# Layer 2's unit-norm attention with transposed scores: the exponential writes the weights of the value matmuls

**Profiler page.** The page is one execution under the profiler, slowest core; times in us unless marked ns, Lnnn a source line. Parts: engine busy times, 40 slices in busy tenths (PEclk is TensorE's granted clock), DMA queues, the critical chain, the costliest instruction groups (busy, mean ns, idle before and its releaser), DMA issues.

```text
span 1133.2 us, 14761 instructions
## 1 busy us (share of the span) xinstructions
PE 718.2 (63%) x4950; PEld 411.0 (36%) x4950; DVE 765.2 (68%) x2766; ACT 342.3 (30%) x582; POOL 494.7 (44%) x353
## 2 busy tenths in 40 slices
PE   6874564784558745952234317778796668877785
PEld 3351231331325513531112214444453446434653
DVE  6756765347769579579999993576675665456643
ACT  2332122231215202431111114333352345234541
POOL 3653623003056017466454331465654981386411
PEclk9876876795769857995655556897896899888988
DMA  9000000000000030000000000000000000000000
GB/s 333 1 1 0 1 1 0 1 0 1 0 1 2 1 134 1 1 1 1 1 1 1 1 0 1 1 1 2 1 1 1 1 1 1 1 1 1 1 1 19
DMA packets 6442, 14.64 MB, mean 13 GB/s; under 512 B 224, under 2 KB 5472, under 8 KB 5600
## 3 DMA queue, kind: packets, MB, share of 16 engines
q1 hardware_dynamic: 6368, 13.71, 3.4%
HBM read 13.19 MB, written 0.52 MB: 12 GB/s over the span
## 4 chain that ended last, share of the span: by engine, by line
DVE 42%; PE 37%; issue 8%; ACT 7%; POOL 5%; DMA 0%; DVEq 0%; POOLq 0%; ACTq 0%
DVE scratch L1647 9%; PE psum L260 7%; DVE best L1640 6%; PE psum L327 5%; PE psum L341 3%; PE psum L353 3%; PE psum L2157 2%; DVE keys L312 2%; DVE prob L2056 2%; DVE top L435 2%; POOL rstd L230 2%; DVE xn L212 2%; DVE bn L205 1%; PE psum L1955 1%; PE psum L368 1%
## 5 line engine op out<-in xcount | busy, mean ns | idle before, releaser
L341 PE MATMUL psum<-w_c,prob 128*128 128x128 f32 x416 | 80.1, 330 | 144.9 <-POOL prob L1668 107.2
L228 POOL TENSOR_SCALAR var_eps<-mv 128x2 f32<-128x2 f32 x60 | 14.4, 239 | 289.1 <-DVE mv L207 289.0
L327 PE MATMUL psum<-keys,qT 128*64 128x512 f32 x384 | 121.5, 730 | 23.0 <-POOL keys L312 14.5
L341 PEld LDWEIGHTS psum<-w_c,prob 128*128 128x128 f32 x416 | 54.2, 165 | 190.1 <-POOL prob L1668 108.7
L524 ACT ACTIVATE prob<-prob 128x512 f32<-128x512 f32 (+1 forms) x72 | 48.2, 679 | 159.1 <-POOL prob L1665 73.3
L312 POOL TENSOR_TENSOR keys<-kcT,w_c 128x1792 f32<-128x1792 f32 (+1 forms) x24 | 79.8, 3326 | 22.2 <-PE psum L327 20.3
L543 ACT COPY probT<-psum 128x512 f32<-128x512 f32 x96 | 55.9, 585 | 107.8 <-PE psum L341 107.4
L1647 DVE MATCH_REPLACE8 scratch<-best,scratch 128x64 f32<-128x64 f32 x384 | 75.8, 256 | 0.0
L312 POOL TENSOR_TENSOR keys<-kT,w_c 128x1280 f32<-128x1280 f32 x24 | 59.3, 2477 | 32.6 <-ACT kT L243 12.2
L238 PE MATMUL psum<-w_c,xn 128*128 128x128 f32 x72 | 26.3, 450 | 70.6 <-DVE xn L212 69.8
L212 DVE TENSOR_SCALAR xn<-x_res,mv,rstd 128x128 f32<-128x128 f32 x96 | 46.6, 544 | 19.3 <-POOL rstd L230 19.3
(11 more groups left out here) (353 smaller groups left out, 1875.5 us busy)
## 6 DMA issues: line engine op xcount, KB each, us to landing
w_early<-in SPq DMA_DIRECT2D x1, 3698.0 KB, 12.5
w_early<-in_0f SPq DMA_DIRECT2D x1, 1745.0 KB, 12.1
w<-in SPq DMA_DIRECT2D x1, 1353.5 KB, 17.3
w_early<-in SPq DMA_DIRECT2D x1, 1220.0 KB, 14.5
w<-in SPq DMA_DIRECT2D x1, 1155.0 KB, 21.4
w_early<-in_0x SPq DMA_DIRECT2D x1, 1116.5 KB, 10.0
keys<-in_ctx SPq DMA_DIRECT2D x2, 512.0 KB, 7.9
x_res<-in_x SPq DMA_DIRECT2D x1, 512.0 KB, 4.2
```

The source lines that it names most:

```text
L327: mm = nc.tensor.matmul(mem[64 * b:64 * b + 64, 512 * g:512 * g + 512], a["q"][:, t * P + 64 * b:t * P + 64 * b + 64], keys[t % 2][:, 8 * ...
L341: mm = nc.tensor.transpose(mem[:, p * P:(p + 1) * P], prob[t % 2][:, p * P:(p + 1) * P], W("ident"))
```

**Timings so far.**

- timed runs: 1125.85, 1129.35, 1131.47 us; median 1129.35
- span of the profiled execution: 1133.2 us (a run of its own, its time not among the three)
- busy over the whole span: TensorE 718.2 us (63%), VectorE 765.2 (68%), ScalarE 342.3 (30%), GpSimd 494.7 (44%)
- chain that ended last, by engine: VectorE 42%, TensorE 37%, issue 8%, ScalarE 7%, GpSimd 5%
- layer 2's unit-norm exponentials (L522): 16, median 615 ns, the first at 439.9 us, the last at 482.3 us

**Computes.**

```python
def _L2_attn_ref(x, Wqkv, Wo, bo):                  # x: normed, (16, 64, 128)
    qkv = x @ Wqkv
    q, k, v = jnp.split(qkv, 3, axis=-1)
    ...                                             # each to (b, t, 16, 8)
    q, k = apply_rope(q), apply_rope(k)
    q = q / jnp.sqrt(jnp.sum(q * q, axis=-1, keepdims=True) + 1e-06)
    k = k / jnp.sqrt(jnp.sum(k * k, axis=-1, keepdims=True) + 1e-06)
    attn = jnp.einsum('bthd,bshd->bhts', q, k) / math.sqrt(HD)
    attn = jax.nn.softmax(attn, axis=-1)
    out = jnp.einsum('bhts,bshd->bthd', attn, v).reshape(b, t, d)
    return out @ Wo + bo
```

**Modification.** For this attention alone, queries take the part of keys: the queries are spread, and a block of keys is stationary while the spread queries stream. The scores come out as (key, query), key positions on the partitions: the even heads on partitions 0 to 63, the odd ones on 64 to 127, and the two halves are now the two sequences, each with all 16 heads. ScalarE's exponential writes straight to `probT`; the transposes and their copies are gone for this stage. The two small transposes ahead of the loop change places: queries first, copied by ScalarE, then keys, copied by VectorE.

```diff
-                a["k_ready"](eng, t // 4)
+                a["q_ready" if a["kind"] == "unit" else "k_ready"](eng, t // 4)
...
-            kt = a["k"][:, t * P:(t + 1) * P].rearrange("p (o k) -> p o k", o=1).broadcast_to([P, hi - lo, P])
+            spread_src = a["q"] if a["kind"] == "unit" else a["k"]
+            kt = spread_src[:, t * P:(t + 1) * P].rearrange("p (o k) -> p o k", o=1).broadcast_to([P, hi - lo, P])
...
-                a["q_ready"](pe, t // 4)
+                a["k_ready" if a["kind"] == "unit" else "q_ready"](pe, t // 4)
             if g == 0:
                 pe.wait_ge(sem["keys_pool"], at(n, "keys_pool", t + 1))
                 fill(pe, f"{n}.s{t}", fulls=2, reads=a["parts"])
-            if g == 1 and a["kind"] != "topk":
+            if a["kind"] != "topk" and g == (0 if a["kind"] == "unit" else 1):
                 pe.wait_ge(sem["keys_dve"], at(n, "keys_dve", t + 1))
             mem = memory(f"{n}.s{t}")
+            if a["kind"] == "unit":
+                wide = keys[t % 2].rearrange("p (a h) k -> p h a k", h=2)
+                for h in range(2):
+                    mm = nc.tensor.matmul(mem[64 * h:64 * h + 64, 512 * g:512 * g + 512],
+                                          a["k"][:, t * P + 64 * g:t * P + 64 * g + 64],
+                                          wide[:, h, :, 64 * g:64 * g + 64], start=True, stop=True)
+                mm.then_inc(full(f"{n}.s{t}"), 1)
+                return
...
-            wait_read(pe, f"{n}.t{t}")
+            unit = a["kind"] == "unit"
+            wait_read(pe, f"{n}.s{t}" if unit else f"{n}.t{t}")
...
+                    col = 512 * b + 64 * p if unit else p * P + 64 * b
                     mm = nc.tensor.matmul(mem[64 * b:64 * b + 64, w * p:w * p + w],
-                                          probT[t % 2][:, p * P + 64 * b:p * P + 64 * b + 64],
+                                          probT[t % 2][:, col:col + 64],
                                           a["v"][:, 2 * t + b, p, :], start=True, stop=True)
...
-                if t < T:
+                if t < T and a["kind"] != "unit":
                     transposes_tensor(pe, a, t, 0)
...
-                if t < T:
+                if t < T and a["kind"] != "unit":
                     transposes_tensor(pe, a, t, 1)
...
                 if t >= 2:
-                    wait_full(act, f"{n}.t{t - 2}", g)
+                    wait_full(act, f"{n}.o{t - 2}")
                 mem = wait_full(act, f"{n}.s{t}", g)
-                nc.scalar.activation(prob[t % 2][:, cols], mem[:, cols], ACT.Exp, scale=a["scale"]).then_inc(read(f"{n}.s{t}"), 1)
+                nc.scalar.activation(probT[t % 2][:, cols], mem[:, cols], ACT.Exp, scale=a["scale"]).then_inc(read(f"{n}.s{t}"), 1)
...
-                    for g in range(2):
+                    for g in range(2) if a["kind"] != "unit" else ():
...
-            for part, c in (("k", 1), ("q", 0)):
+            for part, c in (("q", 0), ("k", 1)):
```

More of the change, by code:

```diff
@@ L538, in attention_scalar @@
                         values_copy(act, a["n"] + ".v", a["v"], 0)
-                    if t >= 2:
+                    if t >= 2 and a["kind"] != "unit":
                         wait_full(act, f"{n}.o{t - 2}")
-                    for g in range(2):
+                    for g in range(2) if a["kind"] != "unit" else ():
                         mem = wait_full(act, f"{n}.t{t}", g)
@@ L584, in attention @@
                 a["less_done"] = lambda eng, t, g: eng.wait_ge(sem["less"], at(n, "less", 2 * t + g + 1))
-            if kind == "unit":
-                a["prob_ready"] = lambda eng, t, g: wait_read(eng, f"{n}.s{t}", g)
-            else:
+            if kind != "unit":
                 a["prob_ready"] = lambda eng, t, g: eng.wait_ge(sem["exp"], at(n, "exp", 2 * t + g + 1))
@@ L1461, in unit_copy_scalar @@
         def unit_copy_scalar(act, half):
-            mem = wait_full(act, f"l2a.k{half}")
-            nc.scalar.copy(kT[:, 512 * half:512 * half + 512], mem).then_inc(read(f"l2a.k{half}"), 1)
+            mem = wait_full(act, f"l2a.q{half}")
+            nc.scalar.copy(qT[:, 512 * half:512 * half + 512], mem).then_inc(read(f"l2a.q{half}"), 1)
         def unit_copy_vector(dve, half):
-            mem = wait_full(dve, f"l2a.q{half}")
-            nc.vector.tensor_copy(qT[:, 512 * half:512 * half + 512], mem).then_inc(read(f"l2a.q{half}"), 1)
+            mem = wait_full(dve, f"l2a.k{half}")
+            nc.vector.tensor_copy(kT[:, 512 * half:512 * half + 512], mem).then_inc(read(f"l2a.k{half}"), 1)
         def unit_vector(dve, half):
```

**After the run.** Change in run time: +0.40%.

The changed kernel takes 1135.51 us (median of 20 runs, 1130.22 to 1139.63) against 1130.39 us before in the same comparison: a ratio of 1.0040, 95% interval 1.0023 to 1.0056. It is slower by 5.1 us. The profiled execution took 1133.41 us, its span is 1131.6 us.

What follows compares the result with a forecast made beforehand. The prediction took the loop through VectorE's normalising and spread to bound the stage's step at 4.73 us, with TensorE partly idle. Terms of -0.2, +0.8 and -2.9 summed to -2.3 us, giving 1127 us, range 1121 to 1133.

Steps and rivals of the forecast that it cites:

- The step will not follow, since VectorE is on the loop: Steady loop: first scores wait for VectorE's spread, so a step stays 4.73 us though TensorE's work falls to about 3.58.
- Four steps give back 0.2 us: Steady loop: four steps of 4.73 us in place of 4.76 save some 0.2 us in all.
- its other side: Steady loop: idle time lowers TensorE's clock, four steps cost 10 us, about 1137 us; slower by over 0.5% given 0.11.
- 0.8 us lost at the start: Stage start: first scores wait for VectorE's first spread, from 437.93 to 439.64; of that 1.7 us, 0.8 is charged.
- 2.9 us saved in the drain: Stage end, last tile's first scores to last value matmuls: about 7.7 us without transposes and copies, in place of 10.56.

Runs made afterwards that it cites:

- the hole ahead of the loop filled: The changed kernel with twelve unread identity transposes in TensorE's queue just ahead of the second half's two small transposes; 1142.75 us against 1130.9, ratio 1.0098.
- The early wait in the first two tiles alone: The kernel before, with the first half of scores also waiting for VectorE's spread, in tiles 0 and 1 only; 1139.48 us against 1130.9, ratio 1.0057.
- the early wait in all tiles: The kernel before, with each tile's first half of scores also waiting for VectorE's spread, transposes and copies kept; 1136.96 us against 1131.9, ratio 1.0039.
- in the others: The kernel before, with the first half of scores also waiting for VectorE's spread, in tiles 2 to 7 only; 1135.14 us against 1130.9, ratio 1.0035.
- the reordered change with fillers: The changed kernel with VectorE's spread moved ahead and eight unread identity transposes per tile replacing the attention transposes; 1132.03 us against 1131.19, ratio 1.0020.

**Why the prediction was wrong.**

The prediction was 1127 us, a gain of 2.3 us; the kernel took 1135.51 us against 1130.39, a ratio of 1.0040, outside the range of 1121 to 1133. That the ratio still lies within 0.5% of 1, to which the prediction gave 0.71, is no credit to its mechanism: it lies on the other side.

**The main cause.** The change takes 1.18 us of TensorE's work out of each tile, but it lets a tile's first scores wait for VectorE's share of the spread, which VectorE issues after it has normalised the tile whose value matmuls stand in the same step. That puts VectorE on the loop, and what holds VectorE up now holds TensorE up: the three steps from tile 4's first scores to tile 7's took 7.14, 6.49 and 5.28 us where they were 4.76. In the first, VectorE's spread took 2.84 us in place of 0.92 and TensorE stood idle for 3.00 us; in the second, TensorE's granted clock was 0.53. With VectorE's spread alone moved ahead of that work, the changed kernel took 1124.2 us, ratio 0.9925 (0.9899 to 0.9951), with steps of 3.74 to 4.00 us; its spread was stretched too, to 2.84 and 2.59 us, but TensorE no longer waited for it. The wait thus costs the change 1.15% of the time, 11 to 13 us, all of its gain and more. Of the 9.0 us between the two profiles 8.3 lie where the order moved, between VectorE's chain that brings tiles 4 to 7 to unit length (the unit-length chain) and the next stage's selection: 43.8 us for 52.1. Two more runs bear it out. That order in the kernel before gave nothing (1.0052), so the gain needs the change; and with eight idle transposes per tile added to the reordered kernel it was gone (1.0020), so it needs TensorE's shorter step.

**"The step will not follow, since VectorE is on the loop": right.** The wait, its place and its size without the clock were as said: 4.73 us were forecast for a step at full clock, with TensorE idle for 1.1 us, and the last step, at a clock of 0.93, took 5.28 us with 1.09 us of idle time ahead of the scores.

**"Four steps give back 0.2 us": the step that failed.** The forecast put VectorE's spread at its 0.92 us, counted 1.1 us of idle time per step as free and kept the clock at 1.00. The three steps took 18.9 us in place of 14.3, by two things.

First, the spread took 2.84 us in the first of these steps, since GpSimd's spread had begun 0.3 us ahead of it: that step took 7.14 us at a clock of 0.95, and a hole of 3.00 us stood in TensorE's queue. The forecast had no term for this. That the stretch alone makes the step so long is seen with the hole ahead of the loop filled, where the same step took 6.81 us at full clock. On this, the Trainium skill (SBUF — State Buffer, "Reading the diagram") says that a VectorE instruction with two SBUF inputs and a GpSimd one that reads SBUF need the same pair of ports, and that whichever starts first holds it for the whole instruction. The trace agrees: VectorE's spread ended 0.81 us after GpSimd's, close to its time when alone (0.93 us).

Second, behind that hole the clock fell: the next scores took 1.57 and 1.96 us for 1.08, and the step 6.49 us at a clock of 0.53. The prediction had named this as its other side, a step of 7.2 us at 1.2 GHz and a time of about 1137 us, and gave it 0.11; but only this one of the steps went that way, and the time came near 1137 by other terms too, so the nearness is partly luck. With the hole ahead of the loop filled, two steps in a row ran at 0.50, took 6.9 us, and the ratio was 1.0098. In them TensorE was busy for 6.7 of the 6.9 us, so holes are not what kept the clock down there; what did is not shown.

**"0.8 us lost at the start": mis-sized, and of another kind.** VectorE's second unit-length chain came no later: from the first squares of the stage to its end it took 36.5 us, 36.8 before. But TensorE waited 2.94 us ahead of the small transposes behind it (1.05 before) and began the loop at half its clock: from the chain's end to tile 4's first scores 7.7 us in place of 5.5, at a granted clock of 0.50 with TensorE busy nearly throughout (7.70 us of 7.76). Its clock had been low ahead of that wait already (scores of 1.98 and 1.95 us). So had that of the kernel before, but there the attention's transposes kept TensorE at work, and the clock was back at their end (four of them took 1.12 us, the next four 0.79, the small transposes 1.27). The early wait in the first two tiles alone, on the kernel before, led to the same start by another way: its scores ran as one dense burst, the clock was up while nothing waited for TensorE (1.08 us a half), and TensorE then stood idle for 4.2 us just before something did; small transposes of 1.97 us, and a ratio of 1.0057.

**"2.9 us saved in the drain": half of it.** From the last tile's first scores to the end of the last value matmuls 9.0 us in place of 10.56; 7.7 were forecast. The clock was 1.00 here. Of the last 3.2 us the last value matmuls are 1.07; ahead of them in TensorE's queue stand head transposes, which waited 0.97 us for VectorE's residual, and an output projection, which waited 0.41 us for ScalarE's copy. The forecast does not say how its 7.7 us came about, so which of these it had left out stays open.

**What was left out.** Behind the drain the clock was low again (0.71 for 1.00), and the way to the selection took 2.5 us more. Together the terms come to 2.2 us lost at the start, 4.6 in the steps, 1.6 saved in the drain and 2.5 lost behind it, 7.8 us with rounding, where the forecast had a saving of 2.3.

**What stays open.** The size of the loss, 0.4%, is not the loop's alone. Four small edits of the kernel before (the early wait in all tiles, in the first two, in the others, and the other order), all of which leave the later steps at 4.76 to 4.9 us, cost it 0.35 to 0.57%. In the one profile of the kernel before, the clock stayed at 1.00 from the unit-length chain to the selection, 44.3 us in all; in every other profile it was low for some of that time, and only the reordered change was as short (43.8 us). So the kernel before seems to sit where the clock happens to be kind, and part of what any change loses may be that; one profile of each does not show how often. In the timed runs, the mean granted clock of the whole launch was 0.764 for the changed kernel, and 0.771 to 0.773 for the kernel before beside the experiments.

Another part lies in the selection, which no edit touched: from its first maximum to its last product it took 179.0 us in the profile before, 181.2 in the changed kernel's and 181.4 to 181.9 in those of the four edits, most of it by one copy on VectorE (told in the last section). The two profiles as wholes even differ the other way from the medians, 1133.2 us before and 1131.6 changed: the code ahead of the stage and behind the selection, untouched as well, was over 11 us shorter in the second.

Nor do the stages account for all of the reordered kernel's 7.7 us: its profile is 0.5 us shorter there, and the rest lies in code that no edit touched, where single profiles differ by 10 us (444.4 us in the reordered kernel's to 454.1 from the last product of the selection to the end; 453.2 before). How much of the 0.9925 is itself luck in that code is thus not settled. On such differences the Trainium skill (TensorE: Matmul & The Clock Gate, "What's actually happening") says that the number of matmuls at the low clock varies from run to run of one kernel, and that the penalty of the clock's ramp (the work done at the low clock until it rises) is under 1% of a typical kernel's span. No run here measures that penalty by itself; the edits of this one stage moved the time by 0.2 to 1.0%, as much as the change itself.

**What to carry to other kernels.**

When work is taken off the engine that fills a loop, draw the new loop through the other engines' program order first: a wait that was hidden becomes the step, the order of the waiting engine's queue is part of the change, and so is what that engine's instruction now runs beside. Do not count the idle time that appears on TensorE as free; price each step at both clocks, and give the lower one a real chance where a change leaves holes in every step. Before a difference of 0.5% is put down to a change, see what a neutral shift of the same stage costs.

**What the runs showed of the hardware that was not expected.**

A fuller TensorE ahead of the loop did not help: with twelve idle transposes in the hole the loop began at full clock, then ran at 0.65 on the mean, and the ratio was 1.0098 where it had been 1.0040. And a copy of 128x16 elements on VectorE in the selection took 0.08 us of the chain in the profile of the kernel before and in that of the reordered change with fillers, and 2.25 us in the other eight. In the kernel before, it began 0.05 us ahead of a GpSimd instruction:

```profile
526.62 0.28 DVE L1650 COPY top<-best 128x16 f32<-128x16 f32 x1
526.67 2.44 POOL L1668 TENSOR_TENSOR prob<-scratch,prob 128x1024 f32<-128x1024 f32 x1
```

In the changed kernel it began 0.06 us behind it, and ended with it:

```profile
529.76 2.37 POOL L1677 TENSOR_TENSOR prob<-scratch,prob 128x1024 f32<-128x1024 f32 x1
529.82 2.34 DVE L1659 COPY top<-best 128x16 f32<-128x16 f32 x1
```

In the reordered change with fillers it began 0.05 us behind it by the record, and was not held:

```profile
527.21 2.44 POOL L1687 TENSOR_TENSOR prob<-scratch,prob 128x1024 f32<-128x1024 f32 x1
527.26 0.18 DVE L1669 COPY top<-best 128x16 f32<-128x16 f32 x1
```

In the other seven it began 0.06 to 0.07 us behind, and took 2.3 us. So the recorded order of the two starts alone does not decide it; a hundredth of a microsecond in the record parted 0.18 us from 2.3.
